# Sorting the tokens by expert in the last mixture-of-experts stage

## What was changed

The last stage takes the form of the third layer's. In 8 rounds it routes the tokens, ranks them within each expert, turns them to token order and scatters each to its two places in DRAM. Then 39 tiles of 256 rows are gathered, turned back, multiplied by one expert's gate, up and down matrices (the expert's weights are copied to a buffer first), and stored. Last, two answers for each token are gathered, weighted and added to a base in token order, which TensorE makes from the residual and the biases of the down projections. The expert weights are loaded in another layout, which holds the biases too.

```diff
                 for t, name in enumerate(("L3_ffn_gate_w", "L3_ffn_up_w")):
-                    sp.dma_start(m.gu3[:, t, :, :], d[name].rearrange("e c f -> c e f")).then_inc(m.l3_in, 16)
-                sp.dma_start(m.down3[:, :, :], d["L3_ffn_down_w"].rearrange("e f c -> (e f) c").rearrange("(t p) c -> p t c", p=P)
-                             ).then_inc(m.l3_in, 16)
+                    sp.dma_start(m.wexp3[:, :, t * F3:(t + 1) * F3], d[name].rearrange("e c f -> c e f")).then_inc(m.l3_in, 16)
+                for q in range(2):
+                    sp.dma_start(m.wexp3[:, :, 2 * F3 + 4 + q * C:2 * F3 + 4 + (q + 1) * C],
+                                 d["L3_ffn_down_w"][:, q * P:(q + 1) * P, :].rearrange("e p c -> p e c")).then_inc(m.l3_in, 16)
 
...
+    yg = m.raw_w1[:, 0:24, :].rearrange("p (s j k) c -> p s j k c", s=3, j=GB)
...
+            def turn(r):
+                if r:
+                    pe.wait_ge(sem["tok"], at("tok", 0, r))
+                for j in range(GB):
+                    last = pe.transpose(ps[2][:, j * S:(j + 1) * S], m.c3t[:, r * N + j * S:r * N + (j + 1) * S], m.ident[:, :])
+                last.then_inc(sem["turned"], 1)
+
...
+            def rank(r):
+
+                pe.wait_ge(sem["used"], at("used", 0, r + 1))
+                out = ps[7][:, 0:GB * E2]
+                chosen = selb[:, r % 2, :, :].rearrange("p j e -> p (j e)")
+                pe.matmul(out, before[:, :], chosen, start=True, stop=False)
+                for i in range(1, GB):
+                    pe.matmul(out[:, i * E2:], ones[:, :], chosen[:, 0:(GB - i) * E2], start=False, stop=False,
+                              skip_group_check=True)
+                pe.matmul(out, ones[:, :], bc(acc[:, :].unsqueeze(1), [P, GB, E2]), start=False, stop=True).then_inc(sem["ranked"], 1)
+
...
+            def turn_in(n):
+                pe.wait_ge(landed[n % 3], x_at[n % 3] + 32 * (n // 3 + 1))
+                if n >= 2:
+                    pe.wait_ge(sem["xg"], at("xg", 0, n - 1))
+                for a in range(2):
+                    last = pe.transpose(ps[4 + n % 2][:, a * P:(a + 1) * P], xs[:, n % 3, a, :], m.ident[:, :])
+                last.then_inc(sem["x_turned"], 1)
+
+            def up(n):
+                pe.wait_ge(sem["xg"], at("xg", 0, n + 1))
+                pe.wait_ge(sem["wdg"], at("wdg", 0, n + 1))
+                if n >= 2:
+                    pe.wait_ge(sem["silu"], at("silu", 0, n - 1))
+                for q in range(2):
+                    last = pe.matmul(ps[n % 2][:, q * TT:(q + 1) * TT], wt[:, n % 3, q * P:(q + 1) * P], xe[:, n % 2, :],
+                                     start=True, stop=True)
+                last.then_inc(sem["pe_gate"], 1)
+                if n >= 2:
+                    pe.wait_ge(sem["hu"], at("hu", 0, n - 1))
+                for q in range(2):
+                    last = pe.matmul(ps[2 + n % 2][:, q * TT:(q + 1) * TT], wt[:, n % 3, F3 + q * P:F3 + (q + 1) * P],
+                                     xe[:, n % 2, :], start=True, stop=True)
+                last.then_inc(sem["pe_up"], 1)
+
+            def down(n):
+                if n >= 2:
+                    pe.wait_ge(sem["y"], at("y", 0, n - 1))
+                pe.wait_ge(sem["hu"], at("hu", 0, n + 1))
+                for a in range(2):
+                    for q in range(2):
+                        last = pe.matmul(ps[6 + n % 2][:, a * C:(a + 1) * C], hu[:, n % 2, q, a * P:(a + 1) * P],
+                                         wt[:, n % 3, DB + q * C:DB + (q + 1) * C], start=(q == 0), stop=(q == 1))
+                last.then_inc(sem["pe_y"], 1)
+
+            pe.wait_ge(sem["tiled"], at("tiled", 0))
+            turn_in(0)
+            turn_in(1)
+            up(0)
+            for n in range(TILES2):
+                if n + 2 < TILES2:
+                    turn_in(n + 2)
+                if n + 1 < TILES2:
+                    up(n + 1)
+                down(n)
+
...
+            def base(r):
+
+                pe.wait_ge(sem["wt"], at("wt", 0, r + 1))
+                if r >= 2:
+                    pe.wait_ge(sem["norm"], at("norm", 0, r - 1))
+                for j in range(GB):
+                    here = ps[r % 2][:, j * C:(j + 1) * C]
+                    pe.matmul(here, m.xt[:, r * N + j * S:r * N + (j + 1) * S], m.ident[:, :], start=True, stop=False)
+                    last = pe.matmul(here, wts[:, r % 2, j * S:(j + 1) * S], m.db3[:, :], start=False, stop=True)
+                last.then_inc(sem["pe_out"], 1)
+
...
+            def take(n):
+                act.wait_ge(sem["x_turned"], at("x_turned", 0, n + 1))
+                if n >= 2:
+                    act.wait_ge(sem["pe_up"], at("pe_up", 0, n - 1))
+                act.activation(xe[:, n % 2, :], ps[4 + n % 2][:, 0:TT], ACT.Copy).then_inc(sem["xg"], 1)
+
+            def give(n):
+                act.wait_ge(sem["pe_y"], at("pe_y", 0, n + 1))
+                if n >= 3:
+                    act.wait_ge(stored[n % 3], y_at[n % 3] + 16 * (n // 3))
+                act.activation(ys[:, n % 3, :, :].rearrange("p a c -> p (a c)"), ps[6 + n % 2][:, 0:TT], ACT.Copy
+                               ).then_inc(sem["y"], 1)
+
+            take(0)
+            take(1)
+            for n in range(TILES2):
+                act.wait_ge(sem["pe_gate"], at("pe_gate", 0, n + 1))
+                if n >= 2:
+                    act.wait_ge(sem["hu"], at("hu", 0, n - 1))
+                for q in range(2):
+                    last = act.activation(silu[:, n % 2, q, :], ps[n % 2][:, q * TT:(q + 1) * TT], ACT.Silu,
+                                          bias=wt[:, n % 3, 2 * F3 + q:2 * F3 + q + 1])
+                last.then_inc(sem["silu"], 1)
+                if n:
+                    give(n - 1)
+                if n + 2 < TILES2:
+                    take(n + 2)
...
+            logits(0)
+            v.wait_ge(sem["ramps"], at("ramps", 0))
+            for r in range(R):
+                choose(r)
+                if r + 1 < R:
+                    logits(r + 1)
+                place(r)
+                weigh(r)
+            v.tensor_copy(acc[:, :], rsum[:, :]).then_inc(sem["placed"], 1)
...
+            def take_expert(n):
+
+                if n >= 3:
+                    v.wait_ge(sem["pe_y"], at("pe_y", 0, n - 2))
+                    v.wait_ge(sem["hu"], at("hu", 0, n - 2))
+                e = v.value_load(owner[0:1, n:n + 1], min_val=0, max_val=E3 - 1)
+                v.tensor_scalar(wt[:, n % 3, :], m.wexp3[:, bass.ds(e, 1), :].rearrange("p e n -> p (e n)"), 1.0, None, ALU.mult
+                                ).then_inc(sem["wdg"], 1)
+
+            def gated(n):
+                v.wait_ge(sem["pe_up"], at("pe_up", 0, n + 1))
+                v.wait_ge(sem["silu"], at("silu", 0, n + 1))
+                if n >= 2:
+                    v.wait_ge(sem["pe_y"], at("pe_y", 0, n - 1))
+                for q in range(2):
+                    last = v.scalar_tensor_tensor(hu[:, n % 2, q, :], ps[2 + n % 2][:, q * TT:(q + 1) * TT],
+                                                  wt[:, n % 3, 2 * F3 + 2 + q:2 * F3 + 3 + q], silu[:, n % 2, q, :], ALU.add, ALU.mult)
+                last.then_inc(sem["hu"], 1)
+
...
+            take_expert(0)
+            take_expert(1)
+            take_expert(2)
+            for n in range(TILES2):
+                gated(n)
+                if 0 < n and n + 2 < TILES2:
+                    take_expert(n + 2)
+                if n == 2:
+                    answer_rows()
+
...
+            def mix(r, k):
+                v.wait_ge(landed[r % 3], g_at[r % 3] + 32 * GB * (r // 3 + 1))
+                for j in range(GB):
+                    other = ps[r % 2][:, j * C:(j + 1) * C] if k == 0 else half[:, r % 2, j, :]
+                    to = (half if k == 0 else y)[:, r % 2, j, :]
+                    last = v.scalar_tensor_tensor(to, yg[:, r % 3, j, k, :], wk[:, k, GB * r + j:GB * r + j + 1], other,
+                                                  ALU.mult, ALU.add)
+                last.then_inc(sem["norm" if k == 0 else "xo"], 1)
+
+            for r in range(R):
+                v.wait_ge(sem["pe_out"], at("pe_out", 0, r + 1))
+                mix(r, 0)
+                v.wait_ge(sem["norm"], at("norm", 0, r + 1))
+                if r >= 2:
+                    v.wait_ge(sent[r % 2], out_at[r % 2] + 16 * (r // 2))
+                mix(r, 1)
...
+            for r in range(R):
+                pool.wait_ge(sem["tok"], at("tok", 0, r + 1))
+                pool.wait_ge(sem["placed"], at("placed", 0, r + 1))
+                for b in range(GB * r, GB * r + GB):
+                    for k in range(2):
+                        pool.indirect_dma_start(m.sorted2[:, :], bass.IndirectOffsetOnAxis(ap=slots[:, b, k:k + 1], axis=0),
+                                                ctok[:, b, :], None).then_inc(scattered, 16)
+            pool.wait_ge(scattered, s_at + 16 * 2 * B)
```

(238 more changed lines are left out.)

191 lines of the change are left out of this document (115 added, 76 removed).

## The program it belongs to

```python
def _L3_ffn_ref(x, router_w, gate_w, gate_b, up_w, up_b, down_w, down_b):
    D_MODEL, D_FF, N_EXPERTS, TOP_K = (128, 256, 8, 2)
    b, s, d = x.shape
    xf = x.reshape(b * s, d)
    n = xf.shape[0]
    router_logits = xf @ router_w.T
    probs = jax.nn.softmax(router_logits, axis=-1)
    topv, topi = jax.lax.top_k(probs, TOP_K)
    mask = jnp.zeros_like(probs).at[jnp.arange(n)[:, None], topi].set(1.0)
    probs = probs * mask
    probs = probs / (probs.sum(axis=-1, keepdims=True) + 1e-09)
    g = jnp.einsum('nd,edf->nef', xf, gate_w) + gate_b
    u = jnp.einsum('nd,edf->nef', xf, up_w) + up_b
    h = jax.nn.silu(g) * u
    expert_out = jnp.einsum('nef,efd->ned', h, down_w) + down_b
    y = jnp.einsum('ne,ned->nd', probs, expert_out)
    return y.reshape(b, s, d)
```

## Where the time went without the edit

| | before |
|---|---|
| time, median of 3 | 2308.16 us (2301.43 to 2308.74) |
| the profiled execution | 2306.64 us, span 2304.5 us |
| busy over the span | PE 2013.5 us (87%), DVE 1267.4 (55%), ACT 1181.4 (51%), POOL 616.3 (27%) |
| last stage, 1894.0 to 2304.5 us | PE busy 383.02 of 410.50 us, DVE 228.54, ACT 121.64, POOL 0.00; granted clock 0.97 |
| gate matmul of that stage (L2570), 128x512 | x256, 611 ns |
| third layer's tiles, 1310 to 1440 us | granted clock over 1300 to 1450 us 0.98 |

### Profiler output for the unedited kernel

How to read it: one execution, slowest core, us unless ns; L and a number is a source line. 1 busy time by engine, 2 the same in 40 slices (tenths; PEclk the granted TensorE clock), 3 DMA queues, 4 the chain that set the end, 5 groups by cost and what they waited for, 6 DMA issues and landing times. The chain is left out here.

```text
span 2304.5 us, 33796 instructions
## 1 busy us (share of the span) xinstructions
PE 2013.5 (87%) x9352; PEld 1120.5 (49%) x9352; DVE 1267.4 (55%) x3070; ACT 1181.4 (51%) x3465; POOL 616.3 (27%) x671
## 2 busy tenths in 40 slices
PE   1999769999599999999988899049999989999998
PEld 1566536656444444444463699014555544444443
DVE  5465558888555555556354432225555555555654
ACT  2344358888366666766734455026666643333332
POOL 4211025555510000000035653744444430000000
PEclk7999869999799999999988999559999999999999
DMA  5000070000344444444411222120000000000000
GB/s 126 10 15 5 1 292 2 1 1 1 110 143 126 134 124 132 128 132 130 144 33 38 60 73 62 50 78 1 1 1 1 0 1 0 10 5 5 5 5 9
DMA packets 90645, 126.32 MB, mean 55 GB/s; under 512 B 16114, under 2 KB 46146, under 8 KB 90530
## 3 DMA queue, kind: packets, MB, share of 16 engines
q1 hardware_dynamic: 80818, 109.15, 15.4%
q0 software_dynamic: 7616, 15.61, 2.6%
q10 hardware_dynamic: 2096, 0.27, 0.1%
HBM read 95.74 MB, written 29.23 MB: 54 GB/s over the span
## 5 line engine op out<-in xcount | busy, mean ns | idle before, releaser
L1329 ACT ACTIVATE arena<-bank,arena 128x128 f32<-128x128 f32 x1024 | 361.8, 380 | 165.2 <-PE bank L1183 68.2
L1519 POOL TENSOR_TENSOR arena<-arena 128x512 f32<-128x512 f32 x256 | 263.4, 1050 | 337.8 <-DVE arena L1410 337.8
L1711 PE MATMUL bank<-arena 128*128 128x512 f32 x544 | 284.0, 604 | 19.2 <-DVE arena L1887 18.5
L1696 PE MATMUL bank<-arena 128*128 128x512 f32 x544 | 280.7, 599 | 0.0
L1887 DVE TENSOR_TENSOR arena<-arena 128x512 f32<-128x512 f32 x256 | 173.8, 690 | 187.6 <-ACT arena L1767 172.7
L1400 DVE TENSOR_REDUCE arena<-bank 128x4 f32<-128x512 f32 x256 | 164.5, 683 | 151.6 <-PE bank L1169 151.4
L1761 ACT ACTIVATE arena<-bank 128x512 f32<-128x512 f32 x272 | 162.1, 596 | 137.0 <-PE bank L1696 136.2
L1329 ACT ACTIVATION_READ_ACCUMULATOR arena<-bank,arena 128x1 f32 x1024 | 224.7, 219 | 0.0
L2650 ACT ACTIVATE arena<-bank,arena 128x512 f32<-128x512 f32 x128 | 87.1, 686 | 208.8 <-PE bank L2570 196.1
L1767 ACT ACTIVATE arena<-arena 128x512 f32<-128x512 f32 x272 | 171.2, 630 | 25.7 <-ACT arena L1761 1.4
L1415 DVE COPY arena<-bank 128x512 f32<-128x512 f32 x256 | 164.7, 683 | 35.8 <-PE bank L1183 35.2
(11 more groups left out here) (455 smaller groups left out, 3243.6 us busy)
## 6 DMA issues: line engine op xcount, KB each, us to landing
arena<-rows SPq DMA_DIRECT2D x512, 128.0 KB, 3.0
sorted<-arena SPq DMA_DIRECT2D x32, 512.0 KB
answers<-arena SPq DMA_DIRECT2D x39, 128.0 KB, 1.8
arena<-x SPq DMA_DIRECT2D x8, 256.0 KB
arena<-L_ffn_W SPq DMA_DIRECT2D x1, 2048.0 KB, 12.3
out<-arena SPq DMA_DIRECT2D x8, 256.0 KB, 2.2
arena<-sorted,arena POOLq DMA_INDIRECT x78, 2.6
rows<-arena SPq DMA_DIRECT2D x16, 64.0 KB, 2.3
```

Of the source, the lines that this page charges most:

```text
L1329: last = act.activation(probs[:, n % 4, i, :], ps[n % 4][:, i * S:(i + 1) * S], ACT.Exp, bias=negmax[:, n % 8, i:i + 1], accum_out=den[:, ...
L1519: pool.tensor_tensor(probs[:, n % 4, :, :], probs[:, n % 4, :, :], bc(recip[:, 1, n % 8, :].unsqueeze(2), [P, HQ, S]), ALU.mult).then_inc( ...
L1696: pe.matmul(ps[n % 2][:, :], m.up1[:, n, :], c1[:, :], start=True, stop=True).then_inc(sem["pe_up"], 1)
L1711: pe.matmul(ps[4][:, :], m.down1[:, n, :], g[:, slot(n), :], start=(n == 0), stop=(n == NT - 1)).then_inc(sem["pe_down"], 1)
```

## On the chip

Run time went down by 4.3%.

The changed kernel takes 2204.3 us (median of 4 runs, 2202.55 to 2208.59) where the kernel before, run beside it, takes 2305.42 us (2301.43 to 2308.74). The ratio is 0.9565, with a 95% interval of 0.9541 to 0.9589: faster by 4.35%, about 101 us. The profiled execution took 2202.55 us, its span is 2200.8 us.

A forecast was written before the change was run, and what follows sets the result against it. The prediction took TensorE to bound the old last stage, about 410 us, and priced the new one at 95 + 123 + 91 = 309 us, a gain of 101 us. It forecast 2207 us, range 2190 to 2236 us.

The forecast's parts named there:

- three parts: New last stage: 95 us to the first gather, 123 us of tiles, 91 us of collection, 309 us for 410.
- routing and scatter: Start of the new stage to first gather: 12 + 81 + 2 = 95 us, bounded by GpSimd's 64 indirect transfers.
- the collection: Last answer to the end: 64 transfers on GpSimd, 88.5 us in the third layer, 91 us with the final store.
- The tile: Expert work per tile: 3.71 - 0.97 = 2.74 us, taken as 2.9; 10 + 39 x 2.9 = 123 us.
- GpSimd's two gathers: In each tile of the new stage: 2.5 us on GpSimd, the lower bound of the tile's time.
- The first scatter: First transfer of the new stage: 12 us taken for the time before it; the third layer's came after 13 us.
- A round of routing: Before the tiles: about 8 us of VectorE for eight transfers costing 10.2 us, so GpSimd bounds the pass.
- The strongest way to be slower: In the tiles: gather-starved TensorE stays at its lower clock, 5.7 us a tile, 2316 us; chance of slower overall 0.04.

## Looking back

### Why the prediction was right

The forecast was 2207 us, a gain of 101 us, made of three parts that follow one another, each priced by the engine that would work without a pause in it. The kernel takes 2204.3 us, also a gain of 101 us. The engine that bounds each part was named rightly. That the two gains agree to the microsecond is partly luck: in the profiled executions the last stage went from 410.9 to 305.2 us, which is 105.7 us less.

**What the change takes away.** The prediction said that the last stage, about 410 us, was bounded by TensorE, which multiplied every token by eight experts where two are wanted. It was busy for 383.0 us of that stage, most of them in the gate, up and down multiplications over all experts (kernel before, 1880 us to the end: count, busy us, mean ns, idle before):

```profile
L2570 PE MATMUL bank<-arena 128*128 128x512 f32 x256 | 135.5, 611 | 9.4 <-DVE arena L2718 9.4
L2572 PE MATMUL bank<-arena 128*128 128x512 f32 x256 | 134.9, 609 | 0.0
L2600 PE MATMUL bank<-arena 128*128 128x512 f32 x256 | 132.8, 602 | 0.0
```

After the change the multiplications of the sorted tokens take one stretch of 124.7 us. This is the main cause of the gain. Between 2020 and 2100 us TensorE is busy for 80.00 of 80 us at a granted clock of 1.00, with 2.84 us for each tile of 256 rows. That TensorE bounded the old stage is read from its profile; no run changes the old stage.

**What the change adds.** The other 180.5 us of the new stage are routing and scatter (91.4 us) and the collection (89.1 us), in which TensorE's work is not the bound. They take back what the smaller multiplication gave beyond 101 us. The prediction priced them at 95 and 91 us: the first by 64 indirect transfers at 0.95 to 1.03 us of work and 0.30 us of issue on GpSimd, the second by the same pass in the third layer, 88.5 us. With half the transfers the kernel took 2136.64 us, and the two passes were 61.0 us shorter together. With half the rows in each of an unchanged number of transfers they were 6.4 us shorter together. So it is the number of transfers that is paid for, and hardly what they move.

The Trainium skill says in "Perfetto Trace Analysis", section "DMA Instruction — SWDGE (GPSIMD)", that the profiler's end of such a transfer is the moment when the last of GpSimd's cores has written its descriptors, not when the data has moved. The trace agrees: transfers follow 0.30 us after the end of the one before, while the gathers of the tiles land a median of 2.6 us after their issue. The Trainium skill says in "DMA: Bandwidth & Descriptors", section "Anatomy of one DMA — SWDGE (gpsimd) path", that one can emit many descriptors before the incremental cost shows. The trace agrees: the second 64 rows of a transfer cost 0.043 to 0.053 us of its 0.94 to 0.97 us.

**The tile.** The prediction took 3.71 us, the period of the third layer's tiles, less 0.97 us for half of its down multiplication, and so came to 2.74 us. It then used 2.9 us, for which it gave no row. A tile costs 2.84 us while nothing disturbs it. Most of the missing 0.10 us lies in the 0.97 us, which are half of the busy time of that multiplication (68.0 us over 35 tiles). Its records overlap with those of the next line, as the third layer's tile in the kernel before shows (start us, us, engine, line):

```profile
1313.06 0.38 PE L2137 MATMUL bank<-arena 128*128 128x128 f32 x2
1313.28 1.89 PE L2147 MATMUL bank<-arena 128*128 128x256 f32 x8
1315.01 1.95 PE L2155 MATMUL bank<-arena 128*128 128x128 f32 x16
1316.79 0.38 PE L2137 MATMUL bank<-arena 128*128 128x128 f32 x2
```

From start to start the down multiplication (L2155) takes 1.78 us of a period of 3.73 us. Half of it is 0.89 us, and 3.73 less 0.89 is 2.84 us.

GpSimd's two gathers were to be the next bound at 2.5 us. With half of the down multiplication left out the tiles took 11.9 us less, GpSimd's waits for TensorE fell from 22.5 to 2.6 us, and the period stopped at 2.60 us. So the order of the two bounds was right, and each lay 0.1 us above its working.

On average the tiles cost 2.91 us (110.5 us over 38 steps between the first and the last answer), mostly for one cause that the prediction did not see. VectorE works out the rows of the answers between two early tiles (4.97 us), TensorE waits 2.40 us for it, and the granted clock from 2010 to 2015 us is 0.71. Two steps are 4.3 us longer for it together; the last two, with no tile behind them, are 1.7 us shorter. That 2.9 us also covered this pause is luck.

**The sizes that were off.** The first scatter was expected 12 us after the stage begins, by the third layer's 13 us, and came after 8.3 us. A round of routing was expected at 8 us and took 7.1 us, which changed nothing, since a round's eight transfers cost 10.2 us. These errors and those of the tiles (123 us expected, 124.7 measured) and the collection (91 and 89.1) add up to 4 us of 309.

**The strongest way to be slower.** The prediction named a TensorE left at its lower level by waits for gathers, 5.7 us a tile and 2316 us. The lower level was there, but where TensorE is not the bound: a granted clock of 0.50 through the scatter and 0.53 in the collection. After the first tiles had kept TensorE busy, the clock was 1.00 between 2020 and 2100 us. The prediction's reason against this rival was that a starved engine's tiles would become bounded by TensorE and fill it again. With half of the down multiplication and nearly all of the up multiplication left out, TensorE waited for 8.6 of 60 us and this was seen: after a wait of 1.96 us a tile took 3.69 us at the lower level, TensorE worked on without a pause, and the next tile took 1.97 us. The granted clock was 0.88 in the worst 20 us, and the gathers kept their pace of 2.6 us a tile. A TensorE with less work than that was not tried.

### What to carry to other kernels

Where the same kernel already has a stage of the new form, read its stretches from the trace (start to first transfer, first gather to last answer, last answer to the end), take out what the new stage does not do, and check in each stretch which engine never pauses. Take a step's price from its start to the start of the next step and not from busy times, which overlap: here that was the difference between 2.74 and 2.84 us a tile. Sorting by expert pays when the multiplications that fall away cost more than two passes of indirect transfers. Those went by their number here: 64 transfers of 128 rows took 80 to 81 us, and half the rows in each of them saved only about 3 us of that.

### What the runs showed of the hardware

Four things were not expected. The time of a multiplication shrank far less than its columns: with TensorE at full speed, four records of 8 columns held the engine for 0.36 us, four of 256 columns for 0.86 us. The records overlap, so their mean durations (241 and 402 ns in that run, over stretches at both clocks) are not what they cost.

Through the scatter and the collection TensorE's clock stays at the lower level (0.50 to 0.53, of 2.4 GHz, so 1.2 GHz), and the work left there is priced by it: with half the transfers, the making of the base at that level, 6.4 us a round, became the bound of the collection. Idle time alone does not explain the level. With half the transfers TensorE's records leave no gap for 36 us at a granted clock of 0.50, and they left none in the 5 us before the clock fell (us; busy time and instructions of PE, of its weight loads, of DVE, ACT and POOL; granted clock, DMA share, GB/s):

```profile
2083.00:2088.00 5.00, 5.00 (x28) 3.60 (x28) 0.00 (x0) 0.84 (x2) 2.57 (x3) 1.00 0.20 55
2088.00:2093.00 5.00, 4.61 (x16) 2.86 (x15) 1.80 (x7) 0.59 (x1) 3.78 (x5) 0.52 0.20 52
2093.00:2129.00 36.00, 36.00 (x110) 24.54 (x109) 14.04 (x50) 2.34 (x4) 24.06 (x26) 0.50 0.36 98
```

What kept the clock down there, no run shows.

The length of a short pause did not settle whether the clock falls. In the changed kernel TensorE paused for 2.40 us, and the granted clock from 2010 to 2015 us was 0.71. With half of the down multiplication left out it paused for 2.89 us at the same place, and the granted clock was 1.00.

And the stage ahead of the change, whose code is the same in the five profiled kernels of the new form, ended up to 8.1 us apart between their executions, which is more than several of the differences read here.
